# The first sequence's tokens, strips and query products of the second attention, issued in the tail of the expert stage ahead of it

## The chip, the cores and the metric

One Trainium2 chip, 8 cores. Every core runs the same program on its own 4 of the 32 sequences (256 tokens of 128 features each), with no traffic between cores. The time is that of the slowest core in device microseconds.

## The reference, cut to what matters

Twelve sublayers run one after the other on x; each normalises x, computes, and adds to x. The four around the change are

```python
x = x + 0.5 * _L0_ffn_ref(_layernorm(x), ...)   # clipped product
x = x + 0.5 * _L1_ffn_ref(_layernorm(x), ...)   # 8 experts, one chosen per token
x = x + _L1_attn_ref(_layernorm(x), w_qkv, w_out, b_out, w_th)
x = x + 0.5 * _L1_ffn_ref(_layernorm(x), ...)
```

The attention in the third line has 16 heads of 64. Token 0 is the beginning-of-sequence token. The others lie in lines of 16, and each query sees token 0, the two lines before its own and its own line up to itself: KEYS = 49 keys. The probabilities of the 16 heads are mixed by the 16 x 16 matrix w_th before they weigh the values. The kernel folds w_q with w_k (fold_qk) and w_v with w_out (fold_vo) for each head, so that keys and values are the normalised tokens themselves.

## The kernel before

`network` runs eight stage functions in a row. Each is a block with one program for each of TensorE (PE), VectorE (DVE), ScalarE (ACT), GpSimd (POOL) and SyncE (SP). A block ends when all engines have arrived; then GpSimd clears the stage's semaphores and the next block begins (line 183, `cleanup_on_exit`). So nothing of a stage overlaps the next one, unless it is written into the block in front. Within a block the order on each engine is that of the code, and semaphores tie the engines.

The stage in front, `ffn1` with `clipped=True` (n = 3), takes the core's 8 token tiles in two turns of 4. In a turn PE makes eight expert products (L781, 4 matmuls each, `product(t, e)`), which go round five banks, and DVE copies the chosen tokens out of each (L828, `keep`). In turn 0 it also makes fold_qk and fold_vo: products L759 into two further banks (`fold_b`, banks 7 and 1), copied by ACT (L768). In turn 1 (`nxt is None`) DVE first takes the statistics of the 4 tiles of the first two sequences for the next stage (`norm_stats(dve, g, ln, None)`, L319 to L329), routes, keeps expert 0, and writes their normalised tokens to `xn` (`norm_apply`, L341). Seven more keeps and the addition to x (L834) follow. PE has only the eight products there, and ACT only the casts of `last_weights` (L736 to L740).

The second attention, `att1` (n = 4), takes its 4 sequences in turn, each in 4 blocks of 64 queries. Its opening, before the first turn, is written out for sequence 0:

- POOL: memset of both strip buffers `xT` (L2728), as the strips have cells that are never written.
- PE: `turn_tokens` (L366), two transposes of `xn` into bank 0.
- ACT: `x_in(0)`, which waits for the memset and the transposes: five copies L2736 to L2740 lay the tokens out as 16 strips of 49 keys.
- PE: `queries` (L2810), 8 products w of 2 matmuls each with 256 columns, strips by fold_qk, in banks 4 and 5 by turns; product w waits until product w - 2 is copied.
- ACT: `queries_in` (L2748), one copy of 512 columns for each w, into `qx`.
- PE: `windows(0, 0)` (L2818), four transposes of strips into bank 0, copied by ACT (L2752), then `scores(0)` (L2831), which waits for all 8 query copies.
- DVE: memset of `prob` (L2705), then `front(0)`: mask (L2647) and maximum (L2652).

From there every block goes through POOL (L2721), exponentials on ACT (L2759), DVE (L2658 to L2665) and PE (`mixing`, L2843, and `weigh`, L2862). For sequences 1 to 3, tokens, strips and queries are issued within the blocks 1 to 3 of the sequence ahead. `outputs` (L2874) closes each sequence.

## Time and profile before

| | us |
|---|---|
| median of 3 runs | 721.77 (715.82 to 722.22) |
| profiled execution, time | 721.77 |
| its span, slowest core (core 6) | 719.9 |
| spans of the eight cores | 707.5 to 719.9 |
| PE busy, share of the span | 613.4, 85% |
| DVE, ACT, POOL busy | 449.5, 294.3, 224.5 |
| mean granted TensorE clock, core 6 | 0.918 |

The profile is that of core 6. A span runs from a core's first instruction to its last, and 1.87 us of the execution's time lie around it. Times in rows are microseconds from the start of that core's span. PE is the matmul engine, PEld its weight loads, which overlap it. The granted clock is 1.00 at 2.4 GHz and 0.50 at 1.2 GHz. Where matmuls of fp32 are counted, a matmul of the code stands as two records.

### The profile page before, as it was taken

The page shows a single profiled execution, that of the slowest core. Times are in us where ns is not written, and L with a number is a line of the kernel's source. Part 1 is how long each engine was busy: PE and PEld are TensorE (multiplying, and loading weights), DVE is VectorE, ACT ScalarE, POOL GpSimd, SP SyncE. Part 2 cuts the span into 40 slices and gives each one's busy share as a digit, 9 for nine tenths or more (in the row PEclk, how much of TensorE's full clock was granted, in tenths as well). Part 3 has the DMA queues.
Part 4 walks back from the last instruction along what each step waited for, and adds up shares of the span by engine and source line. Part 5 has one row for each costly group of instructions (what it writes and reads, how often), then busy time and mean ns, then how long its engine had stood idle before and what let it go on. Part 6 is the DMA issues. An engine that isn't in the chain of part 4 may idle for free. (4 is left out here: it accounts for less than half of the span.)

```text
span 719.9 us, 13692 instructions; the slowest of 8 cores (707.5 to 719.9 us)
## 1 busy us (share of the span) xinstructions
PE 613.4 (85%) x5368; PEld 424.5 (59%) x5368; DVE 449.5 (62%) x1056; ACT 294.3 (41%) x614; POOL 224.5 (31%) x198
## 2 busy tenths in 40 slices
PE   3899999979688898898949896789897779889887
PEld 2676767648566777687915555645454434445444
DVE  5786758726714524352877754568555498898965
ACT  1276566612235353521123232223224467667631
POOL 2323071001101111120133340033324468797550
PEclk9899999968878999998979999779998879999999
DMA  6800000001000000000000000000000333333101
GB/s 179 272 4 2 2 2 2 2 0 46 1 2 1 3 1 2 2 2 1 1 0 1 2 0 1 0 2 0 1 0 23 115 94 111 94 115 97 59 1 30
DMA packets 16223, 22.88 MB, mean 32 GB/s; under 512 B 1776, under 2 KB 12400, under 8 KB 16032
## 3 DMA queue, kind: packets, MB, share of 16 engines
q1 hardware_dynamic: 14320, 21.09, 9.6%
q10 hardware_dynamic: 1840, 0.92, 0.4%
q8 instruction: 43, 0.70, 0.4%
q14 instruction: 20, 0.16, 0.1%
HBM read 18.33 MB, written 3.67 MB: 31 GB/s over the span
## 5 line engine op out<-in xcount | busy, mean ns | idle before, releaser
L2442 POOL TENSOR_TENSOR att_w_fix<-att_miss,att_w 128x512 f32<-128x512 f32 x48 | 65.8, 1384 | 27.3 <-DVE att_w L2399 27.3
L1708 ACT ACTIVATE att_prob<-bank,att_low 128x256 f32<-128x256 f32 x128 | 50.1, 474 | 14.7 <-DVE att_low L1558 11.8
L1558 DVE TENSOR_REDUCE att_low<-bank 128x4 f32<-128x1024 f32 x32 | 39.1, 1223 | 23.8 <-PE bank L1797 23.8
L2118 PE MATMUL bank<-att_q_rows,att_k_rows 72*128 72x256 bf16 x256 | 39.1, 284 | 15.1 <-DVE att_miss L2388 8.3
L2721 POOL TENSOR_TENSOR att_moved<-att_masked,att_low 128x392 f32<-128x392 f32 x16 | 13.5, 841 | 105.9 <-DVE att_low L2652 105.9
L2118 PEld LDWEIGHTS bank<-att_q_rows,att_k_rows 72*128 72x128 bf16 x256 | 22.1, 100 | 37.0 <-issue 15.7
L2874 PE MATMUL bank<-fold_vo,att_aT 128*128 128x128 f32 x256 | 35.2, 305 | 7.6 <-issue 4.4
L1791 PE MATMUL bank<-att_k,att_q_heads 64*64 64x256 f32 x512 | 40.2, 389 | 1.4 <-DVE att_q_steps L1516 0.7
L2085 ACT ACTIVATE att_inv<-bank 128x512 f32<-128x512 f32 x64 | 34.8, 597 | 12.5 <-PE bank L2118 12.5
L2874 PEld LDWEIGHTS bank<-fold_vo,att_aT 128*128 128x128 f32 x256 | 34.0, 218 | 9.6 <-issue 8.3
L2256 ACT ACTIVATE att_th<-bank 128x512 f32<-128x512 f32 x24 | 14.3, 596 | 59.8 <-PE bank L2327 53.0
L2647 DVE TENSOR_TENSOR att_masked<-bank,const 128x392 f32<-128x392 f32 x16 | 9.0, 564 | 46.7 <-PE bank L2831 46.7
L2810 PE MATMUL bank<-att_xT,fold_qk 128*128 128x256 f32 x128 | 35.6, 435 | 2.8 <-ACT att_xT L2740 2.5
L781 PE MATMUL bank<-wt,ffn_xT 128*128 128x128 f32 x256 | 34.7, 296 | 3.1 <-PEq L183 3.1
L2089 ACT ACTIVATE att_inv<-att_inv 128x512 f32<-128x512 f32 x64 | 36.9, 636 | 0.0
L1811 PE MATMUL bank<-const,att_prob 128*128 128x128 f32 x256 | 36.0, 284 | 1.0 <-DVE att_probT L1552 1.0
L2541 PE MATMUL bank<-att_w,att_v 128*32 128x256 f32 x256 | 35.8, 404 | 0.8 <-ACT att_oT L2482 0.8
L2541 PE MATMUL bank<-att_w_fix,att_v 128*32 128x256 f32 x192 | 35.5, 395 | 0.9 <-POOL att_w_fix L2442 0.9
L2163 DVE SCALAR_TENSOR_TENSOR att_hid<-att_th,bank 128x512 f32<-128x512 f32 x24 | 16.4, 684 | 31.4 <-ACT att_th L2256 31.4
L781 PEld LDWEIGHTS bank<-wt,ffn_xT 128*128 128x128 f32 x256 | 32.8, 209 | 4.1 <-issue 3.8
L2222 POOL TENSOR_TENSOR att_hid<-att_hid,att_share 128x512 f32<-128x512 f32 x16 | 20.4, 1273 | 43.7 <-DVE att_hid L2165 43.7
L2388 DVE SCALAR_TENSOR_TENSOR att_miss<-bank,att_inv 128x512 f32<-128x512 f32 x48 | 31.3, 680 | 3.5 <-ACT att_inv L2089 3.5
(414 smaller groups left out, 1425.4 us busy)
## 6 DMA issues: line engine op xcount, KB each, us to landing
att_q_rows<-parts_dram SPq DMA_DIRECT2D x48, 96.0 KB
att_k_rows<-parts_dram SPq DMA_DIRECT2D x48, 96.0 KB
parts_dram<-att_parts SPq DMA_DIRECT2D x7, 384.0 KB, 2.5
wqkv<-in_L_attn_w_qkv_dram SPq DMA_DIRECT2D x1, 1536.0 KB, 10.9
const<-in_const_dram SPq DMA_DIRECT2D x1, 588.0 KB, 5.7
wd<-in_L_ffn_Wd_dram SPq DMA_DIRECT2D x1, 576.0 KB, 8.9
ffn_raw_int<-in_ffn_w_dram SPq DMA_DIRECT2D x1, 576.0 KB, 4.3
x_all<-in_L_attn_x_dram ACTq DMA_DIRECT2D x2, 256.0 KB, 4.6
```

The source lines that it names most:

```text
L781: last = pe.matmul(bank[:, k * P:(k + 1) * P], g["ffn_xT"][:, t, k * P:(k + 1) * P], g["wt"][:, WE1 + e, :], start=True, stop=True)
L1558: dve.tensor_reduce(low[:, u % 2, :], unit_b[u % 2].rearrange("p half two c -> p (half two) c"), AX.X, ALU.max, negate=True).then_inc(low_ ...
L1708: last = act.activation(prob[:, u % 2, two, half, :], unit_b[u % 2][:, half, two, :], ACT.Exp, bias=low[:, u % 2, 2 * half + two:2 * half ...
L1791: pe.matmul(unit_b[u % 2][cols, half, two, :], q_heads[rows, t % 2, 4 * u + 2 * two + m, :, :].rearrange("p h i -> p (h i)"), k[rows, t % ...
L1811: last = pe.transpose(flip_b[two][:, (2 * j + half) * P:(2 * j + half + 1) * P], prob[:, u % 2, two, half, j * P:(j + 1) * P], c("ident"))
L2085: act.activation(inv[:, n % 4, :], den_b[n % DEN][:, :], ACT.Ln).then_inc(logged.sem, 1)
L2089: act.activation(inv[:, n % 4, :], inv[:, n % 4, :], ACT.Exp, scale=-1.0).then_inc(inverted.sem, 1)
L2118: last = pe.matmul(banks[e][:, j * S:(j + 1) * S], k_rows[:, kind, 2 * p + e, j * P:(j + 1) * P], q_rows[:, kind, 2 * p + e, :], start=Tru ...
L2442: pool.tensor_tensor(flat(w_fix[:, place % 4]), miss[:, n % 4, :], flat(w[:, n % 6]), ALU.mult).then_inc(w_pool.sem, 1)
L2541: last = pe.matmul(o_b[32 * grp:32 * grp + 32, 0:S], v[:, t % 2, j, at:at + 32], src, start=(m == 0 and j == 0 and term == 0), stop=(m == ...
L2810: last = pe.matmul(q_b[w % 2][:, m * S:(m + 1) * S], g["fold_qk"][:, 2 * w + m, :], xT[:, t % 2, :, KEYS - 16:KEYS], start=True, stop=True)
L2874: last = pe.matmul(out_ps[:, k * P:(k + 1) * P], aT[:, h, k * P:(k + 1) * P], g["fold_vo"][:, h, :], start=(h == 0), stop=(h == H - 1))
```

## The change

The strips and the query buffer become tensors `strips` and `strip_q` that `network` allocates ahead of stage 3, beside the folds. The opening of `att1` for sequence 0 is taken out of it, but for `windows(0, 0)`, which is now issued behind `scores(0)`. In `ffn1` with `clipped=True`:

- POOL clears the strips behind its memset of `parts`, at the stage's beginning.
- PE transposes the two tiles of sequence 0 behind expert product 5 of the last turn, and issues the 8 query products behind expert product 7. They use the two fold banks.
- ACT makes the strips and copies the 8 query products behind `last_weights`.

The signals for sequence 0 are five new ones of `ffn1`; those of `att1` count from sequence 1.

```diff
--- before.py
+++ after.py
@@ -177,6 +178,8 @@
                 folds = ctx.enter_context(ExitStack())
                 g["fold_qk"] = folds.enter_context(nc.sbuf_tensor("fold_qk", [P, HEADS, P], F32))
                 g["fold_vo"] = folds.enter_context(nc.sbuf_tensor("fold_vo", [P, HEADS, P], F32))
+                g["strips"] = folds.enter_context(nc.sbuf_tensor("strips", [P, 2, S // 16, ROOM], F32))
+                g["strip_q"] = folds.enter_context(nc.sbuf_tensor("strip_q", [P, S // 8, HEADS, 8], F32))
             if n == 5:
                 folds.close()
             g["opened"], g["opens"] = n - 1 in opens, opens.get(n)
@@ -782,6 +785,29 @@
     return last
 
 
+def strips_in(act, x, turned):
+
+
+    first = turned[:, 1:49]
+    act.copy(x[:, 2:15, 1:KEYS], bass.AP(first.tensor, first.offset, [first.ap[0], [16, 13], [1, 48]]))
+    act.copy(x[:, 15, 1:KEYS - 1], turned[:, 16 * 13 + 1:S])
+    act.copy(x[:, 1, 17:KEYS], turned[:, 1:33])
+    act.copy(x[:, 0, 33:KEYS], turned[:, 1:17])
+    return act.copy(x[:, :, 0], turned[:, 0:1].broadcast_to([P, S // 16]))
+
+
+def strip_queries(pe, g, t, w, dst):
+
+    for m in range(2):
+        last = pe.matmul(dst[:, m * S:(m + 1) * S], g["fold_qk"][:, 2 * w + m, :], g["strips"][:, t % 2, :, KEYS - 16:KEYS], start=True, stop=True)
+    return last
+
+
+def strip_queries_in(act, g, w, src):
+
+    return act.copy(g["strip_q"][:, :, 2 * w:2 * w + 2, :], src[:, :].rearrange("p (h o i) -> p o h i", h=2, i=8))
+
+
 def ffn1(nc, g, NB, pre, handed, last_late=(), clipped=False, given=0):
 
 
...
@@ -885,6 +914,8 @@
                     norm_pool(pool, g, before, None)
                 if last_late:
                     pool.memset(g["parts"][:, :, :, :], 0.0).then_inc(parts_clear.sem, 1)
+                if clipped:
+                    pool.memset(g["strips"][:, :, :, :], 0.0).then_inc(strips_cleared.sem, 1)
                 for t in range(turns):
                     norm_pool(pool, g, ln, t)
                 if LENT:
@@ -935,6 +966,13 @@
                 each_turn(act, turns, turn)
                 if last_late:
                     last_weights(act, g, raw_int, pick_wide, last_loaded, cast)
+                if clipped:
+                    act.wait_ge(strips_cleared.sem, 1)
+                    act.wait_ge(tokens_ps.sem, 1)
+                    strips_in(act, g["strips"][:, 0, :, :], misc).then_inc(strips_ready.sem, 1)
+                    for w in range(HEADS // 2):
+                        act.wait_ge(sq_ps.sem, w + 1)
+                        strip_queries_in(act, g, w, fold_b[w % 2]).then_inc(sq_ready.sem, 1)
 
             @block.tensor
             def _(pe):
@@ -971,6 +1009,12 @@
                                 turn_tokens(pe, g, ln, misc, way.xT_ps, nxt)
                             if e == 4:
                                 way.gates(pe, use(nxt), nxt)
+                        elif clipped:
+                            if e == 5:
+                                for k in range(2):
+                                    pe.wait_ge(ln["next"]["xn_ready"].sem, k + 1)
+                                    last = pe.transpose(misc[:, k * P:(k + 1) * P], ln["next"]["xn"][:, k, :], g["c"]("ident"))
+                                last.then_inc(tokens_ps.sem, 1)
                         elif side is not None:
                             if e == 6:
                                 side.tensor(pe, ln, 2)
@@ -981,6 +1025,13 @@
                     turn_tokens(pe, g, ln, misc, way.xT_ps, 0)
                     way.gates(pe, 0, 0)
                 each_turn(pe, turns, turn)
+                if clipped:
+                    pe.wait_ge(strips_ready.sem, 1)
+                    pe.wait_ge(folded.sem, 2 * 4)
+                    for w in range(HEADS // 2):
+                        if w >= 2:
+                            pe.wait_ge(sq_ready.sem, w - 1)
+                        strip_queries(pe, g, 0, w, fold_b[w % 2]).then_inc(sq_ps.sem, 1)
                 if side is not None:
 
                     pe.wait_ge(y_kept.sem, y_kept.at(1, 3))
@@ -2600,13 +2651,12 @@
 
 
     N, B, H = 2, 4, 16
-    U, PAIRS, ROOM, LINES = 8, 4, 64, S // 16
+    U, PAIRS = 8, 4
     BLOCKS = NB * B
     with ExitStack() as ctx:
         sb = lambda name, shape, dt=F32: ctx.enter_context(nc.sbuf_tensor(name, shape, dt))
         ln = norm_parts(nc, g, sb, pre, N, handed)
-        xT = sb(pre + "xT", [P, 2, LINES, ROOM])
-        qx = sb(pre + "qx", [P, S // 8, H, 8])
+        xT, qx = g["strips"], g["strip_q"]
         xw = sb(pre + "xw", [P, 2 * B, P])
         masked = sb(pre + "masked", [P, 2, U, KEYS])
         moved = sb(pre + "moved", [P, U, KEYS])
...
@@ -2725,27 +2775,19 @@
                         if b == 3:
                             bias_in(pool, g, ln, t, B_O1, s["biased"])
 
-                pool.memset(xT[:, :, :, :], 0.0).then_inc(s["xT_cleared"].sem, 1)
                 each_turn(pool, NB, turn)
 
             @block.scalar
             def _(act):
                 def x_in(t):
-                    act.wait_ge(s["xT_ps"].sem, s["xT_ps"].at(t, 1))
-                    x, first = xT[:, t % 2, :, :], turned[:, 1:49]
-                    act.copy(x[:, 2:15, 1:KEYS], bass.AP(first.tensor, first.offset, [first.ap[0], [16, 13], [1, 48]]))
-                    act.copy(x[:, 15, 1:KEYS - 1], turned[:, 16 * 13 + 1:S])
-                    act.copy(x[:, 1, 17:KEYS], turned[:, 1:33])
-                    act.copy(x[:, 0, 33:KEYS], turned[:, 1:17])
-                    act.copy(x[:, :, 0], turned[:, 0:1].broadcast_to([P, LINES])).then_inc(s["xT_ready"].sem, 1)
+                    act.wait_ge(s["xT_ps"].sem, s["xT_ps"].at(t - 1, 1))
+                    strips_in(act, xT[:, t % 2, :, :], turned).then_inc(s["xT_ready"].sem, 1)
 
                 def queries_in(t, ws):
                     for w in ws:
-                        act.wait_ge(q_ps.sem, q_ps.at(t, w + 1))
-
-                        if t >= 1:
-                            act.wait_ge(score_ps.sem, t * B)
-                        act.copy(qx[:, :, 2 * w:2 * w + 2, :], q_b[w % 2][:, :].rearrange("p (h o i) -> p o h i", h=2, i=8)).then_inc(q_ready.sem, 1)
+                        act.wait_ge(q_ps.sem, q_ps.at(t - 1, w + 1))
+                        act.wait_ge(score_ps.sem, t * B)
+                        strip_queries_in(act, g, w, q_b[w % 2]).then_inc(q_ready.sem, 1)
 
                 def windows_in(t, half):
                     act.wait_ge(xw_ps.sem, xw_ps.at(t, half + 1))
@@ -2790,9 +2832,6 @@
                             side.scalar(act, 2 * b + 1)
                         mixed_in(n)
 
-                act.wait_ge(s["xT_cleared"].sem, 1)
-                x_in(0)
-                queries_in(0, range(H // 2))
                 windows_in(0, 0)
                 each_turn(act, NB, turn)
                 weighed_in(BLOCKS - 1)
@@ -2802,13 +2841,11 @@
                 def queries(t, ws):
 
 
-                    pe.wait_ge(s["xT_ready"].sem, s["xT_ready"].at(t, 1))
+                    pe.wait_ge(s["xT_ready"].sem, s["xT_ready"].at(t - 1, 1))
                     for w in ws:
-                        if 8 * t + w >= 2:
-                            pe.wait_ge(q_ready.sem, 8 * t + w - 1)
-                        for m in range(2):
-                            last = pe.matmul(q_b[w % 2][:, m * S:(m + 1) * S], g["fold_qk"][:, 2 * w + m, :], xT[:, t % 2, :, KEYS - 16:KEYS], start=True, stop=True)
-                        last.then_inc(q_ps.sem, 1)
+                        if 8 * (t - 1) + w >= 2:
+                            pe.wait_ge(q_ready.sem, 8 * (t - 1) + w - 1)
+                        strip_queries(pe, g, t, w, q_b[w % 2]).then_inc(q_ps.sem, 1)
 
                 def windows(t, half):
 
@@ -2823,8 +2860,8 @@
                     t, b = n // B, n % B
                     if n >= 1:
                         pe.wait_ge(masked_ready.sem, n)
-                    if b == 0:
-                        pe.wait_ge(q_ready.sem, q_ready.at(t, H // 2))
+                    if b == 0 and t >= 1:
+                        pe.wait_ge(q_ready.sem, q_ready.at(t - 1, H // 2))
                     for u in range(U):
                         line, part = 4 * b + 2 * (u // 4) + u % 2, u // 2 % 2
                         for four in range(4):
@@ -2904,10 +2941,8 @@
                             side.tensor(pe, ln, 2 * b + 1)
                         mixing(n)
 
-                turn_tokens(pe, g, ln, turned, s["xT_ps"], 0)
-                queries(0, range(H // 2))
+                scores(0)
                 windows(0, 0)
-                scores(0)
                 each_turn(pe, NB, turn)
                 weigh(BLOCKS - 1)
                 for k in range(N):
```

## Rows read from the trace of the kernel before

**Rows 1.** Waits between 185 and 212 us, core 6: waiter <- releaser, total, times, longest

```profile
DVE att_masked L2647 <- PE bank L2831: 13.5, 1, 13.5
ACT att_xT L2736 <- POOL att_xT L2728: 12.8, 1, 12.8
```

**Rows 2.** Spans and mean granted clock of three of the eight cores

```profile
core 0: 707.9 us, clock 0.934
...
core 6: 719.9 us, clock 0.918
core 7: 717.1 us, clock 0.925
```

**Rows 3.** Timeline of PE, core 6: start, duration, instruction, count, idle before it

```profile
181.92 9.02 PE L781 MATMUL bank<-wt,ffn_xT 128*128 128x128 f32 x64
194.63 0.41 PE L366 MATMUL bank<-const,xn 128*128 128x128 f32 x2 [3.69 <-PEq L183]
197.52 10.02 PE L2810 MATMUL bank<-att_xT,fold_qk 128*128 128x256 f32 x32 [2.48 <-ACT att_xT L2740]
...
208.21 0.90 PE L2831 MATMUL bank<-att_xT,att_qx 128*32 128x49 f32 x64 [0.24 <-ACT att_qx L2748]
```

**Rows 4.** Timeline of ACT, core 6

```profile
182.57 1.03 ACT L740 CAST pick<-ffn_pick_wide 48x1024 bf16<-48x1024 f32 x1
196.43 0.69 ACT L2736 COPY att_xT<-bank 128x624 f32<-128x624 f32 x1 [12.82 <-POOL att_xT L2728]
...
199.63 0.58 ACT L2748 COPY att_qx<-bank 128x512 f32<-128x512 f32 x1 [2.17 <-PE bank L2810]
201.34 0.59 ACT L2748 COPY att_qx<-bank 128x512 f32<-128x512 f32 x1 [1.12 <-PE bank L2810]
...
203.88 0.58 ACT L2748 COPY att_qx<-bank 128x512 f32<-128x512 f32 x1 [0.32 <-PE bank L2810]
...
207.57 0.58 ACT L2748 COPY att_qx<-bank 128x512 f32<-128x512 f32 x1 [0.32 <-PE bank L2810]
```

**Rows 5.** Timeline of DVE, core 6

```profile
185.75 1.13 DVE L341 SCALAR_TENSOR_TENSOR xn<-x_all,ffn_next_mean,ffn_next_rstd 128x128 f32<-128x128 f32 x4
...
192.55 0.69 DVE L834 TENSOR_TENSOR x_all<-ffn_kept,x_all 128x512 f32<-128x512 f32 x1
194.87 0.91 DVE L2705 MEMSET att_prob<- 128x1024 f32 x1 [1.63 <-PEq L183]
209.26 0.57 DVE L2647 TENSOR_TENSOR att_masked<-bank,const 128x392 f32<-128x392 f32 x1 [13.47 <-PE bank L2831]
```

**Rows 6.** Timeline of POOL, core 6

```profile
164.99 0.52 POOL L887 MEMSET parts<- 128x512 f32 x1
...
194.59 1.80 POOL L2728 MEMSET att_xT<- 128x2048 f32 x1 [9.63 <-POOLq L183]
```

**Rows 7.** Busy time by stretch, core 6: PE, PEld, DVE, ACT, POOL, granted clock, DMA

```profile
191.00:195.00 4.00, 0.37 (x2) 0.20 (x2) 2.24 (x4) 0.00 (x0) 0.41 (x1) 1.00 0.01 2
196.00:202.00 6.00, 4.48 (x11) 3.59 (x12) 0.00 (x0) 2.21 (x7) 0.39 (x1) 0.50 0.00 0
203.00:208.00 5.00, 4.97 (x24) 3.58 (x22) 0.00 (x0) 3.33 (x6) 0.00 (x0) 1.00 0.02 3
```

**Rows 8.** The same view for core 0, in the first blocks of the attention

```profile
205.00:211.00 6.00, 5.44 (x80) 4.31 (x80) 3.91 (x8) 1.00 (x2) 1.20 (x2) 0.50 0.00 0
```

**Rows 9.** Timeline of PE, core 7: the last turn's expert products, the first scores

```profile
180.51 7.71 PE L781 MATMUL bank<-wt,ffn_xT 128*128 128x128 f32 x64
...
205.89 0.32 PE L2831 MATMUL bank<-att_xT,att_qx 128*32 128x49 f32 x9 [0.24 <-ACT att_qx L2748]
```

**Rows 10.** Timeline of PE, core 0: the first scores

```profile
200.39 0.90 PE L2831 MATMUL bank<-att_xT,att_qx 128*32 128x49 f32 x64 [0.24 <-ACT att_qx L2748]
```

**Rows 11.** Timeline of DVE: core 0's, then core 6's first instruction behind the attention

```profile
330.23 0.87 DVE L319 BATCH_NORM_STATS2 ffn_stats<-x_all 128x6 f32<-128x128 f32 x4 [0.95 <-PEq L183]
...
342.53 0.87 DVE L319 BATCH_NORM_STATS2 ffn_stats<-x_all 128x6 f32<-128x128 f32 x4 [0.95 <-PEq L183]
```

More of the change, by code:

```diff
@@ L25 @@
 KEYS = 1 + 3 * 16
+ROOM = 64
 HEAD_ORDER = [4 * group + member for member in range(4) for group in range(4)]
@@ L800, in ffn1 @@
         fold_ps, folded = Signal(nc, pre + "fold_ps"), Signal(nc, pre + "folded", 2)
+        if clipped:
+            strips_cleared, tokens_ps, strips_ready, sq_ps, sq_ready = (
+                Signal(nc, pre + n) for n in ("strips_cleared", "tokens_ps", "strips_ready", "sq_ps", "sq_ready"))
         half, before = (Clipped(nc, g, sb, pre + "half_"), {"next": next_parts(nc, g, sb, pre + "before_")}) if clipped else (None, None)
@@ L983, in _ @@
                 each_turn(pe, turns, turn)
+                if clipped:
+                    pe.wait_ge(strips_ready.sem, 1)
[4 more added lines that the diff above has]
+                        strip_queries(pe, g, 0, w, fold_b[w % 2]).then_inc(sq_ps.sem, 1)
                 if side is not None:
@@ L2618, in att1 @@
         aT = sb(pre + "aT", [P, H, S + 4])
-        s = {n: Signal(nc, pre + n) for n in ("xT_ps", "xT_ready", "out_ps", "xT_cleared", "prob_cleared", "biased", "added")}
+        s = {n: Signal(nc, pre + n) for n in ("xT_ps", "xT_ready", "out_ps", "prob_cleared", "biased", "added")}
         q_ps, q_ready = Signal(nc, pre + "q_ps", H // 2), Signal(nc, pre + "q_ready", H // 2)
```

## The prediction

> **What bounds the kernel now.** I read the views in this order: cores, waits, the four engines' timelines around the border of the two stages, the granted clock by stretch, and the same on other cores. The cores are independent and the slowest one counts. Core 6 is slowest at 719.9 us and has the lowest clock; core 0 ends 12.0 us earlier [rows 2]. The whole kernel is mostly PE work, but PE's busy share says nothing on a border where all engines wait for one chain. The chain that ended last covers only the final stage and bears on nothing here, so I follow the border.
>
> The waits show it: DVE stands 13.5 us before the first mask, for the first scores, and ACT 12.8 us before the first strip copy, for POOL's memset [rows 1]. The reader should split the second wait, for it spans the border. On core 6 PE ends its last expert product at 181.92 + 9.02 = 190.94 [rows 3], and the stage ends with DVE's addition at 192.55 + 0.69 = 193.24 [rows 5]. From there the chain is:
>
> - hand-over of blocks: 193.24 to 194.59, where POOL begins: 1.35 us [rows 5, 6] (PE begins at 194.63, so 1.39 for PE [rows 3]);
> - memset of the strips and its signal, to 196.43: 1.84 us [rows 4, 6]; PE's transposes (0.41) are done long before;
> - five strip copies, to the first query matmul at 197.52: 1.09 us [rows 3, 4];
> - the query products, to the end of the last copy, 207.57 + 0.58 = 208.15: 10.63 us [rows 3, 4];
> - the first scores at 208.21, the first mask at 209.26 [rows 3, 5].
>
> So from DVE's last instruction to the first scores 14.97 us pass, and from PE's last product 17.27 us. The query part is dear because of the clock. PE has almost nothing to do from 191 on; the clock is still 1.00 until 195, is 0.50 from 196 to 202 and 1.00 again from 203 [rows 7]. The copies show both rates: 1.71 us from one to the next in the slow stretch (199.63 to 201.34), and (207.57 - 203.88)/4 = 0.92 us at the full clock [rows 4].
>
> **The change part by part (core 6).**
>
> Memset. It moves to the stage's beginning, behind that of parts, which ends at 165.51 [rows 6]. It takes 1.80 us there too, and the strips are wanted 23 us later. Removed from the chain: 1.84. Uncovered it would cost 1.8 again, the upper bound.
>
> Tokens. Two transposes go between expert products 5 and 6. Their input is there: xn is written by 185.75 + 1.13 = 186.88 [rows 5], while product 5 ends around 181.92 + 6 x 1.13 = 188.7 (9.02/8 = 1.13 each [rows 3]). They cost PE 0.41 at the full clock, 0.45 with the gap. Products 6 and 7 are 0.45 later, for DVE no loss: from 186.88 to 192.55 it does seven keeps, 0.81 each [rows 5], and reaches product 7 only at 191.7. PE's last product now ends at 191.4.
>
> Strips. ACT is free from 183.6 [rows 4]. It copies from 189.2 to 190.3 (the same 1.09), under products 6 and 7. Removed: 1.09. Its cover has 1.1 us of slack; without it PE would stand for that difference only.
>
> Queries. They start at 191.4, right behind a stretch of PE that is full since 181.92, so at a clock of 1.00, as the clock before held that level for over 4 us behind the last product [rows 7]. 8 x 0.92 = 7.4 us of products, and 0.6 for the last copy: 8.0 instead of 10.63, so 2.6 gained. They end at 199.4. The fold banks are free by then: the folds belong to turn 0. DVE's last keeps and addition (to 193.24) now lie under them; that is 1.84 of overlap. DVE waits for nothing of it.
>
> Hand-over. It stays, now behind ACT's last copy instead of DVE's addition: 1.39 us for PE, to 200.8. The view has no border of this kind whose last engine is ACT. Five more semaphores are cleared; from below I take 1.35, from above 1.39 + 0.5.
>
> First scores. They need nothing more and start at 200.8 instead of 208.21: 7.4 us earlier. The sum of the parts agrees: 1.84 + 1.09 + 2.6 + 1.84 = 7.4. DVE's memset of prob, idle work before, now decides: it begins 0.24 behind PE and takes 0.91, against 1.05 from scores to mask [rows 3, 5]. It costs 0.16. So the first mask is 7.2 us earlier. Windows(0, 0) behind the scores costs nothing: the next scores wait for the mask, which takes 0.57 and begins after the scores' end [rows 5], and the copy of the windows is wanted two blocks later. Uncovered it would be 0.8, twice the 0.41 of two transposes [rows 3].
>
> On core 7 the products of the last turn run at the full clock and end at 188.22, and the first scores come at 205.89 [rows 9]. The same steps give 188.22 + 0.45 + 8.0 + 1.39 = 198.1: 7.8 us earlier, 7.7 at the mask.
>
> **A rule that speaks against this.** The queries run dense on all eight cores, and the rows show that at a granted 1.00: PE 4.97 of 5.00 us busy from 203 to 208 [rows 7]. The Trainium skill, TensorE: Matmul & The Clock Gate, section Part 1: The HAM clock gate, tells of a peak-current limit that holds a die at 13/16 of the clock once three of its cores run dense matmuls. By that rule an estimate for the queries would be 7.4 x 16/13 = 9.1, and the sum 5.5 instead of 7.2. By this case's row it is the full clock, and I take the row.
>
> **What the clock does afterwards.** The attention's first blocks load PE lightly, and now a hole of some 2 us lies right ahead of them. On core 0 the clock fell to 0.50 from 205 to 211, in such blocks [rows 8]; that stage took 330.23 - 200.39 = 129.8 us from the first scores to the next stage. On core 6 it took 342.53 - 208.21 = 134.3 [rows 10, 11, 3]. So a fall in the sparse blocks is cheap and one in dense work is not, and where it lies moves the stage within 4.5 us. The Trainium skill, same page and section, says that the low clock is the default and activity lifts it; by that rule a fall right behind the border is to be expected. The rows make such a fall cheap. As core 6 stands at the slow end already, I expect a small gain from the draw: 0.6 us above the 7.2, towards core 7's 7.7.
>
> **Sum.** Span 719.9 - 7.8 = 712.1; with the 1.87 around it 714.0. The profiled execution's 721.77 is the median of the runs shown, so it needs no correction. 1% is 7.2 us, which is about what a measurement of this kernel can tell from no change; the forecast lies just beyond it.
>
> **Rivals.**
>
> A, the forecast: 7.2 to 7.9 us leave every core's border, and the clock later falls about as now. 711.5 to 716.5. Chance 0.52; the 1% line at 714.6 lies within it, so 0.36 beyond and 0.16 short of it.
>
> B, the clock takes it back: the border gains 7.2, but the later stretches at 0.50 fall into the dense work of the second sequence, and a core with a short attention gets a long one (up to 4.5). For it: the spread between core 0 and core 6. Against: core 6 is there already. 714.6 to 719, say 717. Chance 0.18.
>
> C, the same for the better: core 6 gets an attention of 130 to 131 us, which saves 3.3 to 4.5 more. 719.9 - 7.2 - 3.3 = 709.4, time about 711; core 7's 717.1 - 7.7 + 1.87 = 711.3 then counts. Chance 0.15.
>
> D, the queries in the tail do not run at the full clock. Core 6's own last turn took 9.02 against core 7's 7.71 [rows 3, 9]: a slow stretch fell into it. If one covers all eight products, they take 8 x 1.71 = 13.7, 6.3 more, and the change brings 0.9: 720.9; if half, 717.6. The 13/16 rule, at 715.7, is counted here with 0.02. Chance 0.09.
>
> E, slower: the shift puts more of the remaining 500 us under the low clock. The price is in rows 2: 0.016 of mean clock between cores 0 and 6 goes with 12.0 us. The change is worth 7.8, so it ends slower than before once the slowest core's mean clock falls by over 0.010, below 0.908; at 0.902, as far below core 6 as that is below core 0, the time is 714.0 + 12.0 = 726.0. Against: the stages behind the attention are unchanged and start anew at each border. Chance 0.06, of which 0.03 slower by over 1%.
>
> That the change does nothing is in D: it would need all queries cold, or a hand-over that grows by 7 us, for which no row speaks.
>
> **Chances and range.** Faster by over 1%: 0.36 (A) + 0.15 (C) + 0.01 = 0.52. Within 1%: 0.16 + 0.18 + 0.08 + 0.03 = 0.45. Slower by over 1%: 0.03. The range reaches over C and B: 709.0 to 719.0, with about 0.15 left outside.
>
> **What would show it.** Right: no strip memset and no L2810 between the border and the first scores; the first L2831 some 1.4 us behind ACT's last query copy; query copies 0.92 us apart in the tail; clock 1.00 there; the border moved from DVE's to ACT's end, about 6.2 us later in the program's own time than before; from PE's last expert product to the first scores 9.4 us instead of 17.27. Wrong: copies 1.7 us apart; a transpose that waits for xn and holds products 6 and 7; a hand-over of over 1.9 us; an attention from first scores to next stage outside 129.8 to 134.3 us.

## The result, and the profile after

| | before | changed |
|---|---|---|
| median, 11 executions each | 721.77 us | 712.08 us |
| ratio | | 0.9866 (95%: 0.9831 to 0.9900) |
| span of the slowest core, profiled | 719.9 (core 6) | 713.9 (core 7) |
| fastest core, profiled | 707.5 | 698.0 |
| PE busy | 613.4 | 611.1 |

The change makes the kernel 1.3% faster, 9.7 us between the medians. Measured a second time (g1 below) it is 1.0%, with a ratio of 0.9899. The profiled execution took 715.78 us, 3.7 above the median of the changed kernel. I read core 7 in it, as its last expert turn ran at the full clock in both profiles, so that it can be set beside [rows 9]. Timeline of PE, core 7, changed kernel:

```profile
180.49 5.60 PE L784 MATMUL bank<-wt,ffn_xT 128*128 128x128 f32 x48
185.93 0.38 PE L1016 MATMUL bank<-const,xn 128*128 128x128 f32 x2
186.14 2.05 PE L784 MATMUL bank<-wt,ffn_xT 128*128 128x128 f32 x16
188.03 7.50 PE L802 MATMUL bank<-strips,fold_qk 128*128 128x256 f32 x32
197.45 0.90 PE L2868 MATMUL bank<-strips,strip_q 128*32 128x49 f32 x64 [1.91 <-PEq L186]
```

The query products start at the last expert product's end and take 7.50 us; in the kernel before they took 10.02 on core 6 [rows 3]. The last expert product ends at 188.19, the first scores come at 197.45: 9.26 us, where core 7 took 17.67 before [rows 9]. ACT and DVE, same core:

```profile
186.40 0.69 ACT L792 COPY strips<-bank 128x624 f32<-128x624 f32 x1 [4.24 <-PE bank L1016]
...
187.22 0.23 ACT L796 COPY strips<-bank 128x16 f32<-128x16 f32 x1
189.13 0.59 ACT L808 COPY strip_q<-bank 128x512 f32<-128x512 f32 x1 [1.68 <-PE bank L802]
...
195.57 0.59 ACT L808 COPY strip_q<-bank 128x512 f32<-128x512 f32 x1 [0.32 <-PE bank L802]
```

```profile
191.12 0.69 DVE L863 TENSOR_TENSOR x_all<-ffn_kept,x_all 128x512 f32<-128x512 f32 x1
197.69 0.91 DVE L2755 MEMSET att_prob<- 128x1024 f32 x1 [5.88 <-PEq L186]
198.64 0.57 DVE L2697 TENSOR_TENSOR att_masked<-bank,const 128x392 f32<-128x392 f32 x1
```

The strips are ready at 187.45, 0.6 us ahead of their use. The eight query copies are 0.92 us apart. The stage now ends with ACT at 195.57 + 0.59 = 196.16, 4.35 us after DVE's addition at 191.81; the hand-over to PE takes 1.29. The mask starts where DVE's memset ends. The memset of the strips, and the granted clock (the last figure but two):

```profile
164.68 0.52 POOL L916 MEMSET parts<- 128x512 f32 x1
165.14 1.80 POOL L918 MEMSET strips<- 128x2048 f32 x1
```

```profile
188.00:196.00 8.00, 7.53 (x34) 5.39 (x32) 3.46 (x5) 4.54 (x8) 0.00 (x0) 1.00 0.00 0
...
198.00:201.00 3.00, 1.86 (x97) 1.42 (x87) 1.73 (x3) 0.84 (x2) 0.84 (x1) 1.00 0.02 5
201.00:208.00 7.00, 6.05 (x95) 5.02 (x95) 4.96 (x11) 2.47 (x5) 0.98 (x2) 0.76 0.01 2
```

The queries have a clock of 1.00. The mean of 0.76 over 201 to 208 us is a slow stretch: some 3.4 of these 7 us at 0.50, in the first blocks, where [rows 8] had one on core 0.

**A finer measure.** Times of the slowest core scatter by some 10 us from one execution to the next. So I cut each core's span of a profile at three points that all kernels share: DVE's last addition of the expert stage, the first mask, and the next stage's first instruction. "Border" is from the first to the second, "attention" from the second to the third. I also give the mean span of the eight cores, which scatters by 1 to 2. In some executions the cores of a die show a lower granted clock, so the mean spans leave out those of 735 us and more, and of the third batch (f1 to f4), where such executions were most of them (median 738.19 for the kernel before), only profiles are read unless said.

| kernel | border | attention | mean span (executions) | ratio to before |
|---|---|---|---|---|
| before, first batch | 15.37 | 130.29 | 712.8, one | |
| changed, first batch | 6.84 | 130.29 | 702.7 (10) | 0.9866 |
| before, second batch | | | 712.8 (24) | |
| e1 memset alone | 14.46 | 129.20 | 710.2 (10) | 0.9952 (0.9924 to 0.9981) |
| e2 strips, no queries | 12.09 | 130.39 | 710.7 (8) | 0.9975 (0.9921 to 1.0030) |
| e3 queries held | 12.43 | 131.31 | 713.1 (9) | 1.0009 (0.9967 to 1.0051) |
| e4 before, PE kept busy | 13.69 | 129.87 | 709.2 (3) | 0.9890 (0.9824 to 0.9957) |
| before, fourth batch | | | 711.7 (25) | |
| g1 changed | 6.84 | 129.99 | 703.2 (12) | 0.9899 (0.9861 to 0.9937) |
| g2 two edits more | 6.72 | 129.79 | 703.2 (9) | 0.9896 (0.9859 to 0.9933) |
| g3 windows first | 7.44 | 133.68 | 707.1 (8) | 0.9979 (0.9944 to 1.0015) |
| g4 smaller memset | 6.69 | 129.18 | 701.7 (2) | 0.9842 (0.9786 to 0.9897) |

Border and attention are means over the eight cores of the one profiled execution. The border falls by 8.53 us, and the attention behind it has the same mean as before, 130.29. The single cores differ: in the changed kernel the attention takes 128.6 us on two cores, 130.2 on five, and 134.2 on core 7, where the clock is low for most of eleven microseconds near its end:

```profile
315.00:326.00 11.00, 9.40 (x43) 7.52 (x44) 3.22 (x11) 1.88 (x3) 0.00 (x0) 0.53 0.01 1
```

Which core gets such a stretch moves the time of the slowest core. In the fourth batch the mean span falls by 8.5 too (711.7 to 703.2). The first batch gave 10.1, but against a single execution of before; what it has beyond 8.5 is not settled.

### The profile page after: what moved, and what is told of

It is laid out like the page before. It is cut to its first block and busy times, and to the rows that moved or that the text cites. A ratio compares the mean times of both kernels' runs of the same rounds, so it can differ in the third digit from the quotient of the medians.

```text
span 713.9 us, 13692 instructions; the slowest of 8 cores (698.0 to 713.9 us)
## 1 busy us (share of the span) xinstructions
PE 611.1 (86%) x5368; PEld 421.8 (59%) x5368; DVE 449.4 (63%) x1056; ACT 295.3 (41%) x614; POOL 224.4 (31%) x198
## 3 DMA queue, kind: packets, MB, share of 16 engines
q1 hardware_dynamic: 14320, 21.09, 10.1%
## 5 line engine op out<-in xcount | busy, mean ns | idle before, releaser
L1759 ACT ACTIVATE att_prob<-bank,att_low 128x256 f32<-128x256 f32 x128 | 50.4, 477 | 14.5 <-DVE att_low L1609 11.6
L2771 POOL TENSOR_TENSOR att_moved<-att_masked,att_low 128x392 f32<-128x392 f32 x16 | 13.5, 841 | 108.4 <-DVE att_low L2702 108.4
L2169 PEld LDWEIGHTS bank<-att_q_rows,att_k_rows 72*128 72x128 bf16 x256 | 22.3, 101 | 37.3 <-issue 14.5
L2911 PE MATMUL bank<-fold_vo,att_aT 128*128 128x128 f32 x256 | 36.8, 313 | 7.6 <-issue 4.4
L2911 PEld LDWEIGHTS bank<-fold_vo,att_aT 128*128 128x128 f32 x256 | 35.6, 227 | 9.9 <-issue 8.3
L784 PE MATMUL bank<-wt,ffn_xT 128*128 128x128 f32 x256 | 32.4, 283 | 3.1 <-PEq L186 3.1
L784 PEld LDWEIGHTS bank<-wt,ffn_xT 128*128 128x128 f32 x256 | 30.4, 196 | 4.0 <-issue 3.4
L1748 ACT COPY att_probT<-bank 128x512 f32<-128x512 f32 x32 | 18.9, 589 | 33.4 <-PE bank L1862 33.4
L1862 PEld LDWEIGHTS bank<-const,att_prob 128*128 128x128 f32 x256 | 28.3, 144 | 6.2 <-issue 2.6
```

What stands on the lines that cost most here:

```text
L784: last = pe.matmul(bank[:, k * P:(k + 1) * P], g["ffn_xT"][:, t, k * P:(k + 1) * P], g["wt"][:, WE1 + e, :], start=True, stop=True)
L1759: last = act.activation(prob[:, u % 2, two, half, :], unit_b[u % 2][:, half, two, :], ACT.Exp, bias=low[:, u % 2, 2 * half + two:2 * half ...
L1862: last = pe.transpose(flip_b[two][:, (2 * j + half) * P:(2 * j + half + 1) * P], prob[:, u % 2, two, half, j * P:(j + 1) * P], c("ident"))
L2169: last = pe.matmul(banks[e][:, j * S:(j + 1) * S], k_rows[:, kind, 2 * p + e, j * P:(j + 1) * P], q_rows[:, kind, 2 * p + e, :], start=Tru ...
L2911: last = pe.matmul(out_ps[:, k * P:(k + 1) * P], aT[:, h, k * P:(k + 1) * P], g["fold_vo"][:, h, :], start=(h == 0), stop=(h == H - 1))
```

## The experiments

**e1: the memset alone.** The kernel before, with the strips allocated beside the folds and this:

```diff
+                if clipped:
+                    pool.memset(g["strips"][:, :, :, :], 0.0).then_inc(parts_clear.sem, 1)
...
-                pool.memset(xT[:, :, :, :], 0.0).then_inc(s["xT_cleared"].sem, 1)
...
-                act.wait_ge(s["xT_cleared"].sem, 1)
```

> The kernel before, with only the memset of the strips moved: the buffer lies beside the folds and POOL clears it at the beginning of the expert stage. Tokens, strips and queries stay in the attention. Measured from DVE's last addition of the expert stage to the first mask; before it is 15.1 to 15.5 us on the cores whose last turn ran at the full clock, in the changed kernel 6.8. My theory (the gain is a sum: memset 1.84, strips 1.09, queries begun ahead of DVE's end 3.8, clock of the queries 1.65): 13.3 us, as the queries begin 1.84 earlier and are slow for as long as before; the kernel 0.3% faster, which the times hardly show. Rival 1 (the clock carries the gain, and it falls late enough that queries begun earlier stay at 2.4 GHz): 11.6 us. Rival 2 (the memset is covered by PE's transposes and the block's beginning): over 14.5 us.

Border 14.5 to 14.7 us on seven cores (13.5 on core 4, whose last expert turn lay partly under the low clock; below this is "ran slow"), so 0.5 to 0.9 gained there and not 1.84. My theory's 13.3 did not come, and rival 1's 11.6 neither. Rival 2's number did, over 14.5, and in part its reason. Timeline of core 7:

```profile
193.36 0.66 PE L367 MATMUL bank<-const,xn 128*128 128x128 f32 x2 [4.86 <-PEq L184]
...
194.05 0.69 ACT L2738 COPY strips<-bank 128x624 f32<-128x624 f32 x1 [11.56 <-PE bank L367]
...
195.15 9.74 PE L2811 MATMUL bank<-strips,fold_qk 128*128 128x256 f32 x32 [1.13 <-ACT strips L2742]
```

```profile
189.00:193.00 4.00, 0.00 (x0) 0.00 (x0) 2.86 (x4) 0.00 (x0) 0.00 (x0) 1.00 0.00 0
193.00:200.00 7.00, 5.51 (x14) 4.21 (x15) 0.91 (x1) 2.21 (x7) 0.00 (x0) 0.51 0.00 1
```

With the memset gone the strips wait for PE's transposes, next in line: the first copy comes 1.95 us behind the addition (192.10) instead of 3.14 (194.96 against 191.82 in the kernel before), 1.2 earlier. Half of that is given back: the queries take 9.74 us instead of 9.16, because they begin earlier in a stretch that stays slow. On core 7 the clock is low from 193.0 to 199.8, as the kernel before has it from 192.6 to 199.4; both falls come 4.3 to 4.5 us behind the last expert product. So the fall did not follow the queries' start, and an earlier start put more of them into it. The mean span falls by 2.6 us, more than the 0.9 of the border; 1.1 of it is in the attention, whose lengths differ from core to core as above.

**e2: memset, tokens and strips in the tail, queries in the attention.** The changed kernel, with the products and their copies moved back:

```diff
-                    for w in range(HEADS // 2):
-                        if w >= 2:
-                            pe.wait_ge(sq_ready.sem, w - 1)
-                        strip_queries(pe, g, 0, w, fold_b[w % 2]).then_inc(sq_ps.sem, 1)
...
+                for w in range(H // 2):
+                    if w >= 2:
+                        pe.wait_ge(s["sq_ready"].sem, w - 1)
+                    strip_queries(pe, g, 0, w, q_b[w % 2]).then_inc(s["sq_ps"].sem, 1)
+                pe.wait_ge(s["sq_ready"].sem, H // 2)
                 scores(0)
```

> The changed kernel, but the 8 query products of sequence 0 and their copies stay in the attention's opening; memset, tokens and strips are in the tail. From the last addition to the first mask, by my theory: hand-over 1.35, queries and last copy 8.1 at 2.4 GHz or 9.8 when begun cold, 1.2 to the mask: 10.7 to 12.3 us, nearer 12.3, since PE has 4.9 us of idle before them, after which the clock fell in the kernel before. So 4 to 5.5 us later than the changed kernel, 0.6 to 0.75% slower than it and about 0.5% faster than before. Rival 1 (moving the strips alone brings the clock too, PE's hole is short enough): 10.7 at a clock of 1.00. Rival 2 (the overlap with DVE is worth nothing since some other engine ends the stage late): as the changed kernel, 6.8.

Border 12.09, by my theory. Against 15.11 on core 7 before, 3.1 us are gained; memset 1.84 and strips 1.09 in the rows of before make 2.93. Core 7's queries and its granted clock:

```profile
193.75 8.97 PE L802 MATMUL bank<-strips,fold_qk 128*128 128x256 f32 x32 [4.91 <-PEq L186]
```

```profile
189.00:193.00 4.00, 0.00 (x0) 0.00 (x0) 3.10 (x5) 0.00 (x0) 0.00 (x0) 1.00 0.00 0
193.00:194.00 1.00, 0.25 (x1) 0.28 (x2) 0.01 (x1) 0.00 (x0) 0.00 (x0) 0.65 0.04 8
193.00:197.00 4.00, 3.25 (x8) 2.70 (x9) 0.91 (x1) 0.59 (x1) 0.00 (x0) 0.57 0.01 2
```

PE is idle for 4.91 us. The clock is 1.00 for the first 4.4 of them; the 0.65 from 193 to 194 means that it fell near 193.3, some 0.5 us before the queries (on core 1 it fell 1.0 behind their start). It is low for 3.4 us, and the queries pay for it with 8.97 us instead of 7.50. Rival 1 is out, and rival 2 too.

**e3: the queries held until DVE's last addition.** The changed kernel with one wait:

```diff
                     pe.wait_ge(strips_ready.sem, 1)
+                    pe.wait_ge(added.sem, turns)
```

> The changed kernel with one wait more: PE's query products in the tail wait for DVE's last addition, so that they overlap nothing of it. This takes the overlap away and leaves all else. My theory: the queries begin 3.8 us later; the first mask comes 6.8 + 3.8 = 10.6 us after the addition if the clock holds through PE's hole of 3.7 us, 12.2 if it falls within it or right behind. Rival (the gain is the place in the other block, not the overlap): 6.8 to 7.5 us.

Border 12.34 to 12.38 on four cores, 12.43 in the mean: 5.5 us lost, as forecast for a clock that falls. Timeline of PE, core 5, then the queries on core 7:

```profile
191.94 9.14 PE L802 MATMUL bank<-strips,fold_qk 128*128 128x256 f32 x32 [3.69 <-issue]
202.99 1.48 PE L2869 MATMUL bank<-strips,strip_q 128*32 128x49 f32 x64 [1.91 <-PEq L186]
```

```profile
193.85 7.57 PE L802 MATMUL bank<-strips,fold_qk 128*128 128x256 f32 x32 [2.17 <-issue]
```

On core 5 the first scores are slow too, so its border is 12.75. On core 7 the last turn had run slow, PE's hole was 2.17 us instead of 3.69, the clock held, and the border is 10.77, near the 10.6 forecast for that case. Elsewhere 3.8 us are the overlap with DVE, 1.64 the queries' clock (9.14 against 7.50). The rival, that the place counts and not the overlap, is out. But the kernel as a whole stands level with before, although its border is 2.94 shorter: attention 131.31 instead of 130.29, and the rest of the difference lies outside these two pieces. So this one wait costs 10.4 us of mean span against the change (713.1 to 702.7, from two batches), 5.6 of them at the border.

**e4: the clock alone.** The kernel before, in its own order, with idle matmuls that nobody reads:

```diff
+                if clipped:
+                    pe.wait_ge(folded.sem, 2 * 4)
+                    for k in range(14):
+                        pe.matmul(fold_b[0][:, 0:P], g["wt"][:, WE1, :], g["wt"][:, WE1, :], start=True, stop=True)
...
                 turn_tokens(pe, g, ln, turned, s["xT_ps"], 0)
+                for k in range(9):
+                    pe.matmul(out_ps[:, 0:P], g["fold_vo"][:, 0, :], g["fold_vo"][:, 0, :], start=True, stop=True)
```

> The kernel before, in its own order, with idle matmuls of 128 x 128 x 128 on PE, whose results are never read: 14 behind the last expert product (3.4 us, under DVE's keeps) and 9 behind the two transposes of the attention (2.2 us, under memset and strip copies). This prices the clock alone. My theory: the queries run at 1.00, 0.92 us from copy to copy throughout, and the first mask comes 1.65 us earlier: 13.5 us behind the addition on cores at 15.1; some 0.2% of the kernel. Rival 1 (the clock carries most of the gain): 10 us or less. Rival 2 (PE stays cold in the opening in spite of them): 15.1.

Border 13.6 on seven cores (mean 13.69), as expected. The timeline of core 7, the eighth (14.36, its last turn ran slow), shows idle matmuls (L2913, L987), and queries at the full clock:

```profile
188.82 3.29 PE L987 MATMUL bank<-wt 128*128 128x128 f32 x28
...
193.43 0.41 PE L366 MATMUL bank<-const,xn 128*128 128x128 f32 x2 [1.32 <-PEq L183]
...
193.67 2.17 PE L2913 MATMUL bank<-fold_vo 128*128 128x128 f32 x18
...
196.32 7.62 PE L2814 MATMUL bank<-att_xT,fold_qk 128*128 128x256 f32 x32 [0.47 <-ACT att_xT L2744]
```

So of the 8.5 us of border about 1.6 are clock, and both rivals are out there. The whole kernel gained more, 1.1% with an interval of 0.4 to 1.8%, where the border explains 0.23%. Only three executions stand behind its mean span; the excess is not explained by a row.

**f1 to f4.** These are read by their profiles. f1 is the changed kernel again:

> The changed kernel once more, beside the kernel before on the same chip, as the measure for the runs of this batch. From DVE's last addition to the first mask 6.8 us on every core, against 15.1 to 15.5. The border alone is worth 8.5 us, 1.2%; if what the eight cores took beyond it (10 us of mean span) was the placing of the later low-clock stretches and not luck of the batch, it comes again, at a ratio of 0.985 to 0.987; if it was luck, 0.988.

Its ratio was 0.9822 (0.9697 to 0.9946), too wide to decide between 0.985 and 0.988. Its border was 6.82 to 6.87 on six cores; on the other two, 3 and 7, the last turn itself ran slow (8.35).

f2 makes DVE clear prob three times more:

```diff
+                for k in range(3):
+                    dve.memset(prob[:, :, :, :, :], 0.0).then_inc(s["prob_cleared"].sem, 1)
+                    dve.wait_ge(s["prob_cleared"].sem, k + 1)
                 dve.memset(prob[:, :, :, :, :], 0.0).then_inc(s["prob_cleared"].sem, 1)
+                dve.wait_ge(s["prob_cleared"].sem, 4)
```

> The changed kernel with its border made longer and nothing else: DVE clears prob three times more, one after the other, ahead of the first mask, about 0.95 us each. The first mask comes 2.9 us later. Theory 1 (a microsecond at the border is a microsecond of the kernel): the cores' mean span grows by 2.9. Theory 2 (a shift of the border also moves the later stretches at 1.2 GHz onto other work): it grows by 2.9 plus or minus 1 to 3, as in the kernel whose queries wait for the addition, where the border was 3.0 shorter than before and the cores' mean span 0.3 longer.

```profile
191.29 0.91 DVE L2756 MEMSET att_prob<- 128x1024 f32 x1 [5.91 <-PEq L186]
192.49 0.91 DVE L2756 MEMSET att_prob<- 128x1024 f32 x1 [0.28 <-DVE att_prob L2756]
```

That is the timeline of DVE, core 0. One memset and its wait take 1.20 us (192.49 - 191.29), so the border grew by 3.6 and not 2.9. The attention grew as well, though nothing was put into it: 132.65 in the mean, 130.2 on three cores and 134.1 on five, against 128.5 to 130.2 on six of f1's eight and 134.2 on two (mean 130.37). On core 0 the clock is low for most of twelve microseconds:

```profile
193.00:205.00 12.00, 7.62 (x152) 6.38 (x153) 8.13 (x16) 2.65 (x6) 1.68 (x2) 0.57 0.01 1
```

That speaks for theory 2, that a longer hole costs more than itself, but it does not show it: the one execution of f2 under 735 us has a mean span of 710.3, against 706.0 for three of f1, and 4.3 from so few can't be told from 3.6. f3, with six memsets more:

> The same with six memsets more: the first mask 5.7 us later, at the place where the kernel with held queries has it (12.4 us behind the addition), but with its queries at the full clock. Theory 1: mean span grows by 5.7. Theory 2: by another amount, and if only the time of the border counts, by the 10 us that the held queries took; if the clock at the queries counts, by less than that.

Border 13.98, attention 132.22. The border is 1.5 longer than e3's and the attention 0.9. It doesn't tell by time whether cold queries or the hole itself made e3 slow.

f4 puts the transposes behind product 7:

```diff
-                            if e == 5:
+                            if e == 7:
```

> The changed kernel with the two transposes behind expert product 7 instead of behind product 5. The cover of the strip copies is gone: PE stands for 0.4 of transposes and 1.3 for ACT's five copies. The queries begin 1.7 us behind the last product instead of at once, and the first mask comes 6.8 + 1.7 = 8.5 us behind the addition. Rival: PE's own wait for DVE's keeps gave the room for the transposes, so that only 1.3 is lost: 8.1 to 8.3.

```profile
183.28 0.38 PE L1016 MATMUL bank<-const,xn 128*128 128x128 f32 x2
184.86 7.61 PE L802 MATMUL bank<-strips,fold_qk 128*128 128x256 f32 x32 [1.19 <-ACT strips L796]
```

Timeline of PE, core 7. The first scores come 7.3 us behind the addition instead of 5.65, 1.7 later, and the mask 8.5 to 8.8 on seven cores (9.80 on core 1, whose last turn ran slow), as by my theory. That is the price of the cover under which the strips lie.

**g1 and g2: can it go further?** g1 is the changed kernel once more, g2 has idle matmuls in PE's light stretches around the border, and a smaller memset:

```diff
+                    for k in range(3):
+                        pe.matmul(misc[:, 0:P], g["fold_qk"][:, 0, :], g["fold_qk"][:, 0, :], start=True, stop=True)
...
-                dve.memset(prob[:, :, :, :, :], 0.0).then_inc(s["prob_cleared"].sem, 1)
+                dve.memset(prob[:, :, :, :, KEYS:ROOM], 0.0).then_inc(s["prob_cleared"].sem, 1)
...
+                            if t == 0:
+                                for k in range(4):
+                                    pe.matmul(out_ps[:, 0:P], g["fold_vo"][:, 0, :], g["fold_vo"][:, 0, :], start=True, stop=True)
...
                 windows(0, 0)
+                pe.matmul(out_ps[:, 0:P], g["fold_vo"][:, 0, :], g["fold_vo"][:, 0, :], start=True, stop=True)
```

> The changed kernel again, as the measure for the next one on this chip. Border (last addition to first mask) 6.85 us, as in every profile so far. Ratio to the kernel before: 0.985 to 0.989.

> The changed kernel with two edits meant to go further. DVE clears of prob only the 15 cells of 64 that are never written, so its memset falls from 0.91 to about 0.3 us and the first mask waits for the scores alone: border 6.85 - 0.15 = 6.7. And 8 idle fp32 matmuls of 128 x 128 x 128, results never read: 3 behind the last query product, 1 behind windows(0, 0), 4 behind windows(0, 1) of block 0 (0.24 us each at the full clock). If light work of PE after the border is what lets the clock fall there for 3.5 to 5 us in every profile of the change, that fall goes or comes later, and the attention from the first scores to the next stage takes 129.7 rather than 131.4; ratio to the change 0.998. Rival: a fall comes all the same, at the next light stretch, and onto denser work: no gain, up to 0.3% loss.

g1's ratio of 0.9899 lies just outside the 0.985 to 0.989 expected of it, its border of 6.84 on the number. In g2 the slow stretch behind the border is gone on all eight cores; core 1 of g2, by stretch:

```profile
190.00:224.00 34.00, 27.26 (x520) 21.70 (x518) 14.95 (x31) 15.97 (x32) 4.89 (x6) 1.00 0.01 2
224.00:228.00 4.00, 2.83 (x15) 2.86 (x16) 3.83 (x16) 0.56 (x2) 1.55 (x2) 0.69 0.01 4
```

And it brings nothing, as the rival had it: attention 129.79 against 129.99, mean span 703.2 both. The next fall on core 1 comes near 225 us, where g1 has its second. The likely reason, not tested, is that the first blocks wait for each other more than for PE. The border is 0.12 shorter. g4 has the smaller memset alone:

> The changed kernel with the smaller memset of prob alone, no idle matmuls: separates the two edits. Border 6.7 against 6.85; the attention and the clock as in the change. No difference in the time that rounds could show.

Border 6.69, as expected. Its ratio of 0.9842 rests on two executions, and its interval overlaps that of g1; I don't call it faster.

**g3: windows(0, 0) ahead of scores(0).**

```diff
-                scores(0)
                 windows(0, 0)
+                scores(0)
```

> The changed kernel with windows(0, 0) ahead of scores(0) again, its order in the kernel before. The four transposes take 0.66 us on PE ahead of the scores, and DVE's memset of prob hides 0.15 of it: first mask 0.5 us later, border 7.35. Rival (the order is free, as the first block waits on POOL and ACT): the same 6.85.

Border 7.22 to 7.28 on seven cores, 0.4 longer, near the expected 0.5; core 6, whose last turn ran slow, has 8.80 and lifts the mean to 7.44. But by the time of the slowest core the kernel loses nearly all that the change brought (ratio 0.9979), and by mean span 3.9 of 8.5. The attention takes 133.68 instead of 129.99, with every core at 133.2 or more. Timeline of PE, core 1 of g3:

```profile
192.42 0.63 PE L2855 MATMUL bank<-const,strips 128*128 128x128 f32 x4 [1.92 <-PEq L186]
192.97 0.90 PE L2868 MATMUL bank<-strips,strip_q 128*32 128x49 f32 x64
194.64 1.77 PE L2868 MATMUL bank<-strips,strip_q 128*32 128x49 f32 x64 [0.77 <-DVE att_masked L2697]
```

The second scores already take 1.77 us instead of 0.9. By stretch, core 1 of g3, then core 1 of g1:

```profile
193.00:194.00 1.00, 0.87 (x65) 0.74 (x64) 0.57 (x1) 0.59 (x1) 0.00 (x0) 1.00 0.08 16
194.00:201.00 7.00, 5.66 (x119) 4.86 (x123) 3.80 (x8) 2.00 (x4) 1.68 (x2) 0.54 0.01 2
...
285.00:327.00 42.00, 36.08 (x485) 32.22 (x484) 17.35 (x49) 10.13 (x18) 5.07 (x6) 0.88 0.01 2
```

```profile
197.00:201.00 4.00, 4.00 (x80) 3.37 (x78) 2.38 (x6) 1.01 (x2) 0.84 (x1) 0.58 0.00 0
...
283.00:322.00 39.00, 33.47 (x489) 29.84 (x487) 17.35 (x49) 10.50 (x18) 5.07 (x6) 0.96 0.01 2
```

The clock falls one microsecond into the scores and stays low for nearly 7 us. In g1 it is low for 3.4 us and falls near 197, some 5.5 us behind the first scores at 191.30. The attention's last 40 us also have 0.88 instead of 0.96. All eight cores of g3 have both the long low stretch behind the border and more of the low clock at the end. That the order does it is shown, since nothing else differs; why four transposes ahead of the scores move the fall is not. The Trainium skill, TensorE: Matmul & The Clock Gate, section Part 4: PE-mode transpose, states that a transpose doesn't count as busy PE in the same way as other matmuls. By that rule PE's hole would last 0.6 us longer for the clock with the windows first; no run here has other matmuls in their place, so none shows it.

## Why the prediction was right or wrong

The forecast of 714.0 lies 1.9 above the measured 712.08. That they are so near is in part luck, as the slowest core's time hangs on which core draws a long attention. In the profile core 6 got 130.20 us instead of 133.27, as in rival C, and core 7 134.22 instead of 130.06, as in rival B. The times could not tell the sum from others; the border can, on core 7.

- **Memset, tokens, strips.** 1.84 and 1.09 off the chain: 2.93, and e2 shows 3.1. As parts of the change they were right. The reading of before was thin at one place: I wrote that the transposes are done long before the memset. They end 1.1 us before it on core 7 (1.35 on core 6), and e1 shows what that means for the memset by itself: 0.5 to 0.9 us, not 1.84.
- **Tokens' price on PE.** I charged 0.45; the last expert product ends at 188.19 against 188.22 before. The transposes take 0.21 from start to start, and in the kernel before PE stood 0.2 us once in this turn, for a keep of DVE (core 7). This term is the largest miss in the sum.
- **Queries.** 8.0 us with the last copy; measured 196.16 - 188.03 = 8.13. Clock 1.00 in the tail on all eight cores, 7.50 us each. Rival D is out, and with it for this stretch the 13/16 rule that the prediction took from the Trainium skill, TensorE: Matmul & The Clock Gate, section Part 1: The HAM clock gate. A granted 0.81 does occur elsewhere: f1, core 6, from 160 to 168 us, while cores 4 and 5 of the same die had 0.91 and 0.95 then. Its own queries, later, took 7.50 us.
- **Overlap with DVE.** The prediction has 1.84 for core 6, whose last turn ran slow; its steps on core 7 give 191.82 - 188.67 = 3.15. Measured there: 3.8, mostly as the products end some 0.5 earlier than forecast. e3 prices it at 5.5 together with the clock of 1.64.
- **Hand-over.** 1.39 forecast, 1.29 measured; ACT as the last engine and five semaphores more cost nothing.
- **DVE's memset of prob** decides the first mask: 0.16 forecast, and g4 and g2 give back 0.12 to 0.15 by shrinking it.
- **Sum on core 7.** Forecast 7.8 at the scores and 7.7 at the mask; measured 17.67 - 9.26 = 8.4 and 15.11 - 6.83 = 8.3. All of the 0.6 is the 0.45 and the 0.10 above.
- **Windows behind scores.** I wrote that this order costs nothing, and 0.8 at most. This is the step that failed: the order is a large part of the gain. Undone, it costs 0.4 at the border and 3.7 in the attention (g3), so of the 8.5 us of mean span that the change brings in that batch, 3.9 hang on this order. I looked only at who waits for the windows and not at what stands first behind PE's hole.
- **The clock afterwards.** I expected a fall in the first blocks and called it cheap. It came on seven of eight cores in g1, and g2, without it, is no faster. I added 0.6 for the draw; in the fourth batch there is none (8.5 of 8.5). The range of the attention was given as 129.8 to 134.3 from first scores; after the change it is 129.7 to 135.4. So one of my signs of being wrong came, by 1.1 us on core 7.

Rival A held in its path and not in its size: 8.3 to 9.2 us left each core's border, not 7.2 to 7.9. Rival E, a later loss to the clock, is what e3 and g3 show for other edits at the same place: each is small in itself, and cost 3.3 (g3) and 4.8 us (e3) of mean span beyond what it did to the mean border. f2's profile points the same way, with 2.3 us of attention.

## What to carry to other kernels

Where a block border empties every engine, look for the chain that opens the next block and start it behind the last product of the block in front: here it overlapped the engine that ends that block, and found PE's clock still high. Take the whole chain, since one link alone uncovers the next and begins earlier in the slow stretch (1.84 us became 0.5 to 0.9). Try real matmuls ahead of transposes behind the hole: here that order was worth 3.9 us of mean span, for a reason that is not shown. When a change's effect on the slowest core is lost in scatter, cut the cores' spans at shared instructions and compare means over cores.

## What was not expected of the hardware

- Four transposes, 0.63 us together, ahead of the first scores instead of behind them lengthened the low clock behind the border to nearly 7 us on all eight cores, from 3.4 us on seven and none on one, and the attention by 3.7 us in the mean (g3 against g1).
- The clock held 1.00 for 4.4 of 4.91 us of idle PE (e2, core 7), so nearly all of what the low clock cost was paid by the queries behind the hole.
- Taking away a slow stretch of 3.4 us in the attention's first blocks changed nothing that could be seen (g2: 129.79 against 129.99 us).
